# Masked attention: the mask applied to the scores in PSUM, ahead of two exponentials

## What was changed

The adjacency is packed as the sign of (adj - 0.5), so that the mask is +1 or -1. VectorE takes min(mask x 1e5, score) from PSUM into ex, and ScalarE makes the exponential of ex twice: into ph in fp16, then in place in fp32. The cast of ph is gone, and the buffer of the scores comes free with the mask.

```diff
                 nc.scalar.activation(packed[:, slot, g * part:g * (part + 1), :], raw[slot][:, g * part:g * (part + 1), :],
-                                     ACT.Sign).then_inc(adj_packed, 1)
-
-            def high(n, slot):
+                                     ACT.Sign, bias=minus_half[:, 0:1]).then_inc(adj_packed, 1)
+
+            def exps(n, s):
+
+                slot = s % EB
+                act.wait_ge(masked, n + 1)
                 wait(act, av_done, n - EB + 1)
-                act.wait_ge(masked, n + 1)
-                nc.scalar.copy(ph[:, slot, :], ex[:, slot, :]).then_inc(hi_done, 1)
-
-            def exps(n, s):
-                act.wait_ge(scores_ready, n + 1)
-                wait(act, lo_done, n - EB + 1)
-                nc.scalar.activation(ex[:, s % EB, :], sc[:, (s + 1) % 2].rearrange("p a n -> p (a n)"), ACT.Exp,
-                                     scale=1.0 / SCALE ** 2).then_inc(exp_done, 1)
+                nc.scalar.activation(ph[:, slot, :], ex[:, slot, :], ACT.Exp, scale=1.0 / SCALE ** 2).then_inc(hi_done, 1)
+                nc.scalar.activation(ex[:, slot, :], ex[:, slot, :], ACT.Exp, scale=1.0 / SCALE ** 2).then_inc(exp_done, 1)
...
             def masks(n, n_c, s):
                 slot, pair = s // CHUNK_STEPS % 2, s % CHUNK_STEPS
+                dve.wait_ge(scores_ready, n + 1)
+                dve.wait_ge(mask_ready, n_c + CHUNK_STEPS)
+                wait(dve, lo_done, n - EB + 1)
+                nc.vector.scalar_tensor_tensor(
+                    ex[:, s % EB, :].rearrange("p (a n) -> p a n", a=STEP),
+                    mask[:, slot, :, STEP * pair:STEP * (pair + 1)].rearrange("p n a -> p a n"), FAR,
+                    sc[:, (s + 1) % 2], ALU.mult, ALU.min).then_inc(masked, 1)
+
+            def low(n, slot):
                 dve.wait_ge(exp_done, n + 1)
-                dve.wait_ge(mask_ready, n_c + CHUNK_STEPS)
-                both = ex[:, s % EB, :].rearrange("p (a n) -> p a n", a=STEP)
-                nc.vector.scalar_tensor_tensor(
-                    both, mask[:, slot, :, STEP * pair:STEP * (pair + 1)].rearrange("p n a -> p a n"), 0.0,
-                    both, ALU.is_gt, ALU.mult).then_inc(masked, 1)
-
-            def low(n, slot):
-                dve.wait_ge(hi_done, n + 1)
                 nc.vector.tensor_tensor(pl[:, slot, :], ex[:, slot, :], ph[:, slot, :], ALU.subtract)\
                   .then_inc(lo_done, 1)
...
             def scores(n, m0, s, k_off):
-                wait(pe, exp_done, n - 1)
+                wait(pe, masked, n - 1)
```

More of the change, by code:

```diff
@@ L44, in adjacency_attention @@
     SCALE = 16.0
+    FAR = 1e5
     NORM_MIN_SQ = 1e-4 ** 2
@@ L390, in _ @@
                 exps(n, n)
-                if n > 0:
-                    high(n - 1, (n - 1) % EB)
                 if n > 1:
@@ L411, in turn @@
                     exps(n, s)
-                    high(n - 1, (s - 1) % EB)
                     last = isinstance(n, int) and n >= TOTAL - CHUNK_STEPS
@@ L424, in _ @@
             turns(act, turn, last_apart=True)
-            high(TOTAL - 1, (TOTAL - 1) % EB)
             act.wait_ge(x_loaded, LOAD * BLOCKS)
```

## The computation

```python
Qn = _cos_normalize(features @ Wq.T)          # features: 8192 x 256, H = 128
Kn = _cos_normalize(features @ Wk.T)
att = softmax(where(adj > 0, Kn @ Qn.T, -9e15), axis=1)   # adj: 8192 x 8192 int32
prop = att @ features                          # rows without neighbours keep their features
return layernorm(x + 0.5 * prop + 0.5 * features)
```

## The kernel as it stood

| what | before |
|---|---|
| time, median of 3 | 2097.57 us (2097.18 to 2097.84) |
| the profiled execution | 2096.97 us, span 2095.2 us |
| TensorE busy, whole span | 2072.3 us (99%) |
| VectorE, ScalarE, GpSimd busy | 1568.2, 1577.9, 135.4 us |
| TensorE busy in the window 1000 to 1120 us | 120.00 us |
| VectorE, ScalarE busy in that window | 88.06, 91.50 us |
| one mask on VectorE (L471): at 277.50 us | 1.22 us |
| exponential (L357), cast (L352), pack (L346), mean of one | 1025, 1038, 1060 ns |
| low part (L477), mean of one | 1220 ns |

### One profiled run, no edit

One profiled execution on the slowest core, in us unless ns is written; L12 is line 12 of the kernel. 1 busy time (PEld: TensorE's weight loads), 2 busy tenths in 40 slices (PEclk: granted clock), 3 DMA queues, 4 the chain that ended last, 5 costly groups with the idle time before them and its releaser, 6 DMA issues.

```text
span 2095.2 us, 38809 instructions
## 1 busy us (share of the span) xinstructions
PE 2072.3 (99%) x12160; PEld 1212.9 (58%) x12160; DVE 1568.2 (75%) x1915; ACT 1577.9 (75%) x1727; POOL 135.4 (6%) x123
## 2 busy tenths in 40 slices
PE   7999999999999999999999999999999999999998
PEld 5777555555555555555555555555555555555676
DVE  6888877768686776867768686776868677686776
ACT  6777777777777777777777777777777777777775
POOL 4455000000000000000000000000000000000000
PEclk9999999999999999999999999999999999999999
DMA  9777866767667676766767666676766767676673
GB/s 191 196 187 186 167 140 131 166 136 156 134 142 156 131 163 138 156 131 140 160 126 165 140 150 136 140 162 130 158 140 133 156 136 163 131 156 140 137 151 65
DMA packets 557398, 310.16 MB, mean 148 GB/s; under 512 B 20272, under 2 KB 545584, under 8 KB 557360
## 3 DMA queue, kind: packets, MB, share of 16 engines
q1 hardware_dynamic: 556624, 309.15, 68.7%
q10 hardware_dynamic: 736, 0.52, 0.1%
HBM read 297.53 MB, written 12.06 MB: 148 GB/s over the span
## 4 chain that ended last, share of the span: by engine, by line
PE 97%; DMA 1%; DVE 1%; issue 0%; ACT 0%; SPq 0%; POOL 0%; POOLq 0%; DVEq 0%; ACTq 0%
PE acc L732 37%; PE acc L733 19%; PE sc L701 10%; PE sc L700 10%; PE sc L699 10%; PE acc L674 3%; PE acc L744 1%; PE acc L743 1%; PE acc L745 1%; PE acc L718 1%; PE acc L722 1%; PE acc L720 1%; PE acc L686 1%; DMA k_split<-acc_s 0%; DMA raw<-adj 0%
## 5 line engine op out<-in xcount | busy, mean ns | idle before, releaser
L732 PE MATMUL acc<-xc,ph 128*128 (+1 forms) x3584 | 1189.0, 379 | 1.9 <-ACT acc_s L366 1.9
L471 DVE SCALAR_TENSOR_TENSOR ex<-mask,ex 128x1024 f32<-128x1024 int8 x512 | 646.2, 1262 | 480.7 <-ACT ex L357 478.8
L733 PE MATMUL acc<-xc,pl 128*128 (+1 forms) x3584 | 976.9, 273 | 0.0
L357 ACT ACTIVATE ex<-sc 128x1024 f32<-128x1024 f32 x512 | 524.7, 1025 | 461.1 <-PE sc L701 460.1
L477 DVE TENSOR_TENSOR pl<-ex,ph 128x1024 f16<-128x1024 f32 x512 | 624.8, 1220 | 0.0
L732 PEld LDWEIGHTS acc<-xc,ph 128*128 128x128 f16 x3584 | 350.6, 98 | 425.5 <-issue 2.3
L346 ACT ACTIVATE packed<-raw 128x1024 int8<-128x1024 int32 x512 | 542.5, 1060 | 1.7 <-DMA raw<-adj 1.7
L352 ACT CAST ph<-ex 128x1024 f16<-128x1024 f32 x512 | 531.7, 1038 | 0.4 <-DVE ex L471 0.4
L733 PEld LDWEIGHTS acc<-xc,pl 128*128 128x128 f16 x3584 | 350.7, 98 | 87.8
L699 PE MATMUL sc<-kk,qh 128*128 (+1 forms) x1024 | 388.1, 379 | 0.0
L700 PE MATMUL sc<-kk,qh 128*128 (+1 forms) x1024 | 388.1, 379 | 0.0
(11 more groups left out here) (75 smaller groups left out, 789.2 us busy)
## 6 DMA issues: line engine op xcount, KB each, us to landing
raw<-adj SPq DMA_DIRECT2D x1024, 256.0 KB, 4.6
x_row<-x SPq DMA_DIRECT2D x96, 128.0 KB, 3.7
xt<-x_t SPq DMA_DIRECT2D x15, 512.0 KB, 5.9
out<-y SPq DMA_DIRECT2D x60, 128.0 KB, 3.9
y<-x SPq DMA_DIRECT2D x32, 128.0 KB, 2.7
k_split<-acc_s SPq DMA_DIRECT2D x14, 256.0 KB, 5.3
kk<-k_split SPq DMA_DIRECT2D x14, 256.0 KB, 4.2
xt<-x_t SPq DMA_DIRECT2D x2, 256.0 KB, 4.1
```

The lines of the kernel that those rows point to most:

```text
L357: nc.scalar.activation(ex[:, s % EB, :], sc[:, (s + 1) % 2].rearrange("p a n -> p (a n)"), ACT.Exp, scale=1.0 / SCALE ** 2).then_inc(exp_d ...
L471: nc.vector.scalar_tensor_tensor(both, mask[:, slot, :, STEP * pair:STEP * (pair + 1)].rearrange("p n a -> p a n"), 0.0, both, ALU.is_gt, ...
L732: nc.tensor.matmul(acc[:, t, :], ph[:, slot, cols], x_both, start=(first and u == 0), stop=False)
L733: last = nc.tensor.matmul(acc[:, t, 0:D], pl[:, slot, cols], x_hi_u, start=False, stop=(stop and u == STEP - 1))
```

## Measured

Change in run time: +13.4%.

The change makes the kernel slower: 2377.43 us (2375.65 to 2379.53) against 2097.38 us, a ratio of 1.1337 (95% interval 1.1317 to 1.1357), so 280 us more.

A forecast was written before the change was run, and what follows sets the result against it. TensorE was taken to bound the kernel where the change acts, with no slack later. Nothing from the 15 later blocks and 60 us lost in block 0, on 2097 us, gave 2158 us, range 2130 to 2180.

The forecast's parts named there:

- direction: Whole kernel: the change makes it slower, chance 0.93, against 0.02 for faster and 0.05 for within 0.2%.
- the circle of block 0: Block 0: both exponentials wait for the mask, pack and square behind them; 8.7 us a step, 8.0 at short mask, against 6.22.
- the 60 forecast: Block 0: loss taken as 60 us, from 69 at most over 28 steps with a square, or 50 at the short mask.
- I expect nothing from those 15 blocks: Later 15 blocks: TensorE has no idle time and the change leaves it alone there, so no time gained or lost.
- 5 us of room: Later blocks: the mask's new place on the path to the scores' buffer has some 5 us of room.
- The counter-case: Block 0: projections, four steps ahead, absorb the longer chain; TensorE keeps 6.22 us, time stays 2097 us; within 0.2%, chance 0.05.

## Review

### Why the prediction was wrong

The prediction said 2158 us, of which 60 lost in block 0 and nothing in the 15 blocks after it. The kernel took 2377.43 us.

**Main cause.** In the changed kernel ScalarE's exponentials wait for VectorE's mask of the same step, and ScalarE's pack of the next mask chunk stands behind them in its order. VectorE's transpose waits for that pack, and the next mask for the transpose. This circle of two steps takes 8.12 us where TensorE needs 7.79, and it is closed, so every pass that enters it adds to the time: the 15 later blocks lost some 224 us of the 280, and block 0 lost 56 in a circle of its own. That it is the order, and not the passes, is shown by moving the pack ahead of the exponentials in blocks 1 to 15: all passes stay, and the time falls from 2377.43 to 2159.93 us. With pack and square ahead of the exponentials everywhere it was 2103.65 us, against 2097.38 before the change. That such a wait is enough without the new passes is shown from the other side: the kernel before, with nothing but its cast moved so that it waits for the mask of its own step, took 2413.38 us, though there the circle of the later blocks runs within one step (exponential, mask, cast, pack, next exponential), and not through the transpose.

**What held: direction and block 0.** The prediction closed the circle of block 0 (mask, exponentials, pack, square, sum of squares, power, normalisation, split, mask) and put it at 8.0 us a step with a mask of 1.22 us. The trace has 8.08 with a mask of 1.21, and block 0 lost 56 us for the 60 forecast. With the square alone ahead of the exponentials the kernel took 2338.12 us, 41 of these 56 us less in block 0; the rest came back when the pack went ahead as well (188.84 us for block 0, 189.51 before the change), since the split, and through the transpose the normalisation, stand behind it.

**What failed: "I expect nothing from those 15 blocks".** The step weighed the work of each engine against the step (three passes on ScalarE, two and a half on VectorE) and then one wait alone, that of TensorE for the scores' buffer, and called its 5 us of room enough. Both statements can be true of a kernel that is late all the same: in the middle of the kernel (1000 to 1120 us) ScalarE was busy 86.13 of 120 us and VectorE 80.44, with TensorE at 110.58. What was left out is the way back, from the mask through ScalarE's order and the pack to the next mask. The circle of block 0 was traced, the one of the later blocks, with the same pack in it, was not. Its sum could have been made from durations before the change: one mask 1.22, four passes for the exponentials at about 1.03, two packs at 1.06 and one transpose at 0.70 come to 8.16 us, above TensorE's 7.79 and near the 8.12 measured. That it comes so near is in part luck. In the trace neighbouring ScalarE passes overlap by some 0.09 us each; less the short gaps where one engine hands over to another, that takes about 0.25 us off such a sum, and the longer passes of the changed kernel put about 0.2 on. With the durations of before and this overlap it is 7.9 us by estimate, still above 7.79.

**What it cost.** A later block takes 139.89 instead of 124.65 us. By estimate about 6 us of the 15 are the steady circle. About 9 are lost in the block's first eight steps, where ScalarE's four copies of the sums and VectorE's row work, for which there was room before, fall into the circle and are added in series. Both parts vanished when the pack was moved (124.92 us).

**What was not the main cause.** The pack with a bias tile takes 1134 ns instead of 1060, and the second exponential 1041 ns for a cast of 1038. Inside the closed circle the longer passes count, with about 0.2 of the 0.33 us that two steps are late, by the estimate above. With the pack moved ahead of the exponentials ScalarE had room for all of them: a later block took 124.92 us, against 124.65 before the change. The Trainium skill (ScalarE: Activation LUTs, "What ACT_TABLE_LOAD costs") gives about 280 ns plus 0.833 ns an element with a bias pointer, an estimate of 1133 ns for 1024 elements; the trace agrees, with 1134. TensorE's clock was halved at the head of block 7 after its idle time (granted 0.52 from 980.60 to 986.79 us), but VectorE waited for scores there only 0.17 and 0.49 us; the clock rose again, from a mean of 0.967 to 0.996, once the pack was moved.

**The counter-case.** That the projections, four steps ahead, would absorb the longer chain in block 0 did not come about: the sum of squares of step n+4 stands on the same two in-order engines as the mask of step n, and is part of the circle.

The Trainium skill (Trainium Architecture — The Big Picture, "Inside one NeuronCore") says that each engine has an instruction stream of its own and that they meet only through semaphores. The traces agree: the loss is made of waits of one engine for another, with ScalarE idle 3.50 us and VectorE 2.46 us in turn in a block 0 step of 8.08.

### What to carry to other kernels

When a wait is put ahead of an instruction, list what stands behind it in the same engine's order, and follow each of these to where it comes back to the producer; the time of each such circle, over the number of steps that it spans, is a lower bound of the step, however idle the engines are. Before the change, a cast that ran one step late kept the circle open. If a wait for the same step must be taken, first run the work that other engines need for the next step: here that gave back 274 of 280 us (2103.65 us for 2377.43).

### What the runs showed of the hardware

VectorE's mask in block 0 took 1.90 us before, with mask and ex both in SBUF, while GpSimd's subtractions ran (81.76 to 83.92 us, beside the mask at 83.10). In the kernel after, with the scores read from PSUM, it takes 1.21 us (at 86.67 us) beside a GpSimd subtraction of the same kind. GpSimd before and after:

```profile
82.88 1.04 POOL L294 TENSOR_TENSOR y<-y 128x510 f32<-128x510 f32 x1
```

```profile
86.44 1.04 POOL L296 TENSOR_TENSOR x_row<-x_row 128x510 f32<-128x510 f32 x1
```

In later blocks, where GpSimd hardly works, it is 1.22 us in both kernels. With the old mask and the cast moved to its own step, block 0 ran at 7.78 us a step and the mask still took 1.89 us beside such a subtraction, so the slower pace of the block is not what shortened it. The Trainium skill (GPSIMD Engine Reference, "1. Specifications") says that GpSimd shares SBUF interfaces with VectorE and contends with its instructions that have two SBUF inputs; the trace agrees for the mask, with 1.90 against 1.21. No run changes the place of the operand alone.

TensorE's clock fell with the long wait shown above and not with the short ones of block 0. After the idle time of 6.67 us at the head of block 7 a 512-column matmul took 0.61 to 0.63 us, at 1.2 GHz, until 986.54 us, and 0.38 us at 2.4 GHz from 986.79 on; the granted clock was 0.52 from 980.60 to 986.79 us and 1.00 from there to 1010. In block 0 of the same run (60 to 100 us), where TensorE's longest wait was 1.76 us, it was 1.00.
